# A second scan input gets its own buffer and an earlier place on GpSimd; convolution taps kept for one layer only

**Profile.** One profiled execution on the slowest core, in us unless ns is written; L12 is line 12 of the kernel. 1 busy time (PEld: TensorE's weight loads), 2 busy tenths in 40 slices (PEclk: granted clock), 3 DMA queues, 4 the chain that ended last, 5 costly groups with the idle time before them and its releaser, 6 DMA issues.

```text
span 12058.5 us, 94250 instructions
## 1 busy us (share of the span) xinstructions
PE 8904.7 (74%) x26272; PEld 2246.7 (19%) x26272; DVE 10157.8 (84%) x6020; ACT 7059.9 (59%) x10794; POOL 9743.3 (81%) x4231
## 2 busy tenths in 40 slices
PE   6876677876779667778777777787677976777746
PEld 2211111211112111212112121122111221121112
DVE  3899988899889988889888897898888888888841
ACT  4665555664556555576556765566655665557726
POOL 3799988888888988888888887888888888888830
PEclk8875566865779567778677776787677976777756
DMA  4666688566776566556675668766677656655530
GB/s 98 138 140 127 132 145 147 141 133 135 147 146 147 133 142 162 135 124 153 151 165 131 126 147 147 143 142 137 132 148 150 142 131 153 146 142 125 122 97 6
DMA packets 1781576, 1630.40 MB, mean 135 GB/s; under 512 B 1323950, under 2 KB 1325264, under 8 KB 1781052
## 3 DMA queue, kind: packets, MB, share of 16 engines
q1 hardware_dynamic: 1781052, 1624.37, 62.0%
HBM read 624.25 MB, written 194.51 MB: 68 GB/s over the span
## 4 chain that ended last, share of the span: by engine, by line
issue 24%; POOL 19%; DVE 19%; PE 19%; ACT 8%; SPq 6%; DMA 5%; DVEq 0%; POOLq 0%; ACTq 0%
POOL pr L1593 12%; DVE ps L1501 8%; DVE hs L1516 8%; POOL dur L1601 4%; PE ps L836 3%; PE ps L1001 3%; SPq L702 3%; PE ps L805 3%; POOL us L1584 2%; DVE hs L1512 2%; PE ps L988 2%; ACT dec L1255 2%; DMA sd<-y_d 1%; PE ps L963 1%; PE ps L979 1%
## 5 line engine op out<-in xcount | busy, mean ns | idle before, releaser
L1593 POOL TENSOR_TENSOR pr<-hs,crep 128x1024 f32<-128x1024 f32 x3072 | 7190.3, 2353 | 1506.3 <-DVE hs L1516 956.4
L1516 DVE TENSOR_TENSOR_SCAN hs<-dec,carry,ps 128x1024 f32<-128x1024 f32 x1728 | 4054.2, 2346 | 233.8 <-ACT dec L1255 10.3
L988 PE MATMUL ps<-sbc,selb 96*128 96x512 bf16 x4608 | 1859.3, 496 | 2013.1 <-DVE hs L1516 1292.4
L1501 DVE TENSOR_TENSOR ps<-ps,dur 128x1024 f32<-128x1024 f32 x2304 | 2788.6, 1210 | 556.2 <-PE ps L988 420.1
L1255 ACT ACTIVATE dec<-dtr,ac 128x1024 f32<-128x1024 f32 x2304 | 2611.2, 1136 | 372.1 <-DVE hs L1516 371.6
L1001 PE MATMUL ps<-pr,red 128*32 128x512 f32 x12288 | 2290.0, 828 | 79.7 <-POOL pr L1593 73.8
L1262 ACT ACTIVATE carry<-hs 128x1 f32<-128x1 f32 x2304 | 457.3, 199 | 2688.8 <-DVE hs L1516 2311.4
L1601 POOL TENSOR_TENSOR dur<-dur,brep 128x1024 f32<-128x1024 f32 x768 | 1805.9, 2351 | 124.1 <-DMA brep<-bc_d 110.4
L1512 DVE TENSOR_TENSOR_SCAN hs<-ps,carry,dur 128x1024 f32<-128x1024 f32 x576 | 1342.4, 2337 | 330.3 <-POOL dur L1601 247.9
L1516 DVE TENSOR_TENSOR_SCAN hs<-dec,zero,ps 128x1024 f32<-128x1024 f32 x576 | 1351.2, 2346 | 82.2 <-ACT dec L1255 11.0
L805 PE MATMUL ps<-xb,tapw 96*96 96x512 f32 x2304 | 1200.1, 643 | 37.9 <-ACT sd L1091 35.5
(11 more groups left out here) (220 smaller groups left out, 6883.4 us busy)
## 6 DMA issues: line engine op xcount, KB each, us to landing
dtr<-de SPq DMA_DIRECT2D x768, 512.0 KB, 8.0
dur<-us SPq DMA_DIRECT2D x768, 512.0 KB, 8.6
crep<-bc_d SPq DMA_DIRECT2D x512, 512.0 KB, 5.4
ust<-u_d SPq DMA_DIRECT2D x256, 384.0 KB, 6.7
y_d<-yst SPq DMA_DIRECT2D x768, 128.0 KB, 4.4
sd<-y_d SPq DMA_DIRECT2D x448, 192.0 KB, 5.1
brep<-bc_d SPq DMA_DIRECT2D x128, 512.0 KB, 5.8
u_d<-sd SPq DMA_DIRECT2D x64, 384.0 KB, 3.1
```

The lines of the kernel that those rows point to most:

```text
L988: mm = pe.matmul(ps[:, SLOT + 2 * (n % RS) + hf, :], selb[:, i % GT // 2, :], sbc[:, w % 2, B * hf:B * (hf + 1)], start=True, stop=True)
L1501: dve.tensor_tensor(slot(n), slot(n), dur[:, 2 * (G % 2) + i % 2, :], ALU.mult).then_inc(bu_v, 1)
L1516: dve.tensor_tensor_scan(hs[:, n % RH, :], dec[:, others(n) % RD, :], slot(n), init, ALU.mult, ALU.add).then_inc(scan_v, 1)
L1593: pool.tensor_tensor(pr[:, n % RP, :], hs[:, n % RH, :], crep[:, q, :], ALU.mult).then_inc(prod_g, 1)
```

**Starting point.**

- time, median of 3: 12069.41 us
- profiled execution: its own time / span: 12060.41 us / 12058.5 us
- VectorE busy: 10157.8 us (84%)
- GpSimd busy: 9743.3 us (81%)
- TensorE matmuls busy (weight loads beside them): 8904.7 us (74%) (2246.7 us)
- ScalarE busy: 7059.9 us (59%)
- granted TensorE clock, mean: 0.726 of full speed

**Reference program.**

```python
# x: (4, 64, 64, 96); inner width 192, 16 states, 4 scan directions
x = x + L0_conv(_gn(x), ...)     # selective scan block, layer 0
x = x + L1_conv(_gn(x), ...)     # selective scan block, layer 1
# inside both: depthwise 3x3 convolution of xz's first half, silu, then per direction
def step(h, inp):
    u_t, dt_t, B_t, C_t = inp
    h = jnp.exp(dt_t[..., None] * A) * h + (dt_t * u_t)[..., None] * B_t[:, :, None, :]
    y = jnp.einsum('bkdn,bkn->bkd', h, C_t)
    return (h, y)
...
t = t + L2_attn(_ln_t(t), ...);  t = t + L2_ffn(_ln_t(t), ...)
t = t + L3_attn(_ln_t(t), ...);  t = t + L3_ffn(_ln_t(t), ...)
```

**Change tried.**

`bup` is a new buffer of 128 x 1024. Of a group's two inputs on GpSimd the odd one (tile 7) goes to `bup` and is made right behind product 0; the even one (tile 6) stays in place and behind product 3. The scans wait for the counts in the new order. B's rows of the next window are loaded in tile 21 of the window, not in tile 1 of their own. The second `delta_u` moves from tile 18 to tile 21. To make room the folded convolution taps are kept for one layer; at each of the three changes of layer they are loaded and multiplied again.

```diff
+        bup = sb("bup", [128, T])
-        tapw = sb("tapw", [XROWS, 2 * TAPS * D])
+        tapw = sb("tapw", [XROWS, TAPS * D])
+        wx = sb("wx", [CH, 2, D])
...
             def pre(j, overlapped):                       # SyncE
+                if switched(j):
+                    sp.wait_ge(cu_p, C8 * UNITS * done.pre)
+                    sp.dma_start(tap, a[("L0_", "L1_")[l] + "conv_w"].partition_broadcast(CH)).then_inc(tap_in, 16)
...
+            load_b(0)
             load_u(1)
             for w in range(W):
...
                     if i == 1:
-                        load_b(w)
                         load_c(NQ - 1, w)
...
+                        if i == 21:
+                            load_b(w + 1)
                         if i in (19, 21, 23):
                             load_c((i - 19) // 2, w + 1)
...
+                after(pe, tap_v, switches(j))             # TensorE, before the first convolution
...
-            for l in range(2):                            # VectorE, at the start
-                for t in range(TAPS):
-                    dve.tensor_tensor(tap[:, l, t, :], wx[:, l, :], convb[:, l, t, :], ALU.mult)
+            dve.tensor_tensor(tap, tap, wx[:, 0, :].unsqueeze(1).to_broadcast([CH, TAPS, D]), ALU.mult)
...
+                        if switched(j):                   # VectorE, in pre
+                            dve.wait_ge(tap_in, 16 * switches(j))
+                            dve.tensor_tensor(tap, tap, wx[:, l, :].unsqueeze(1).to_broadcast([CH, TAPS, D]),
+                                              ALU.mult).then_inc(tap_v, 1)
...
-                    dve.wait_ge(bup_g, 2 * G + i % 2 + 1)
-                    dve.tensor_tensor_scan(hs[:, n % RH, :], slot(n), dur[:, 2 * (G % 2) + i % 2, :], init,
+                    dve.wait_ge(bup_g, 2 * G + 2 - i % 2)
+                    dve.tensor_tensor_scan(hs[:, n % RH, :], slot(n), bup[:, :] if i % 2 else dur[:, 2 * (G % 2), :], init,
...
             def input_on_pool(n):
                 w, G, j = n // NT, n // GT, n % 2
-                pool.wait_ge(bu_v, others(n - 2) + 1)
-                if n % NT == GT - 2:
+                if n % NT == GT - 1:
                     pool.wait_ge(brep_in, 16 * (w + 1))
                 v = dur[:, 2 * (G % 2) + j, :]
-                pool.tensor_tensor(v, v, brep[:, :], ALU.mult).then_inc(bup_g, 1)
+                if j:
+                    pool.wait_ge(du_in[G % 2], 32 * (G // 2 + 1))
+                    after(pool, scan_v, n - GT + 1)
+                    to = bup[:, :]
+                else:
+                    pool.wait_ge(bu_v, others(n - 2) + 1)
+                    to = v
+                pool.tensor_tensor(to, v, brep[:, :], ALU.mult).then_inc(bup_g, 1)
...
                     product(w * NT + i)
-                    if i % GT in (3, 4):
+                    if i % GT == 0:
+                        input_on_pool(w * NT + i + 7)
+                    if i % GT == 3:
                         input_on_pool(w * NT + i + 3)
-                    if w + 1 < W and i in (17, 18):
-                        delta_u(i - 17, w + 1)
+                    if w + 1 < W and i in (17, 21):
+                        delta_u((i - 17) // 4, w + 1)
```

More of the change, by code:

```diff
@@ L282, in build_program @@
         brep = sb("brep", [128, T])
+        bup = sb("bup", [128, T])
         carry = sb("carry", [128, NT])
         sd = sb("sd", [128, 4096])
-        tapw = sb("tapw", [XROWS, 2 * TAPS * D])
-        tap = tapw[0:CH, :].rearrange("p (l t d) -> p l t d", l=2, t=TAPS)
+        tapw = sb("tapw", [XROWS, TAPS * D])
+        tap = tapw[0:CH, :].rearrange("p (t d) -> p t d", t=TAPS)
+        wx = sb("wx", [CH, 2, D])
         dtw = tapw[XD:XROWS, 0:2 * K * D].rearrange("p (l k d) -> p l k d", l=2, k=K)
@@ L344, in build_program @@
         pp = sd[0:CH + 1, 3936:4032]
-        convb = dtr[0:CH, :, :].rearrange("p r t -> p (r t)")[:, 0:2 * TAPS * D].rearrange("p (l t d) -> p l t d", l=2, t=TAPS)
         durf = dur[:, :, :].rearrange("p r t -> p (r t)")
-        wx = durf[0:CH, 0:2 * D].rearrange("p (l d) -> p l d", l=2)
         selb_f = durf[0:CH, 384:896].rearrange("p (q n) -> p q n", q=NQ)
@@ L423, in build_program @@
         x_in = sem("x_in")
+        tap_in, tap_v = sem("tap_in"), sem("tap_v")
         st_v = sem("st_v")
@@ L497, in landed, with switches, switched @@
             return (one, size * (m + 1)) if overlapped else (of_lane[c % LANES], size * (c // LANES + 1))
+        def switches(j):
+            return sum(order[n][1] != order[n - 1][1] for n in range(1, j + 1))
+        def switched(j):
+            return j > 0 and order[j][1] != order[j - 1][1]
         def x_lead(job, overlapped):
@@ L517, in _ @@
                 load(wz[:, l, :], a[p + "in_w"][:, D:2 * D])
-                load(convb[:, l], a[p + "conv_w"].partition_broadcast(CH))
+                if l == 0:
+                    load(tap, a[p + "conv_w"].partition_broadcast(CH))
                 load(cb[:, l, :], a[p + "conv_b"][:, :])
@@ L804, in pre @@
                         if t < TAPS:
-                            mm = pe.matmul(bank, tap[:, l, t, h * CH:(h + 1) * CH],
+                            mm = pe.matmul(bank, tap[:, t, h * CH:(h + 1) * CH],
                                            xb[:, c * ROWS + t // 3:c * ROWS + t // 3 + ROWS, t % 3:t % 3 + SIDE],
@@ L1623, in _ @@
             run(beside(plan[NSC + 1], stages, False))
-NWEIGHTS = 2 * 12 + 2 * 8 + 11
+NWEIGHTS = 2 * 12 - 1 + 2 * 8 + 11
 SET_V, SET_G = 5, 2
```

**Forecast.** VectorE, the tightest engine in the scan stages, was taken to bound the kernel: of 360.8 us waiting for GpSimd's inputs 300 go, four tenths return, so 12069 - 180 = 11889, predicted 11890 us, range 11750 to 12040.

**After the run.** Faster: a run takes 2.4% less time than it did.

The changed kernel takes 11774.73 us (median of 4 runs, 11761.17 to 11780.08) beside 12068.14 us for the kernel before: ratio 0.9759, 95% interval 0.9732 to 0.9786, or 293 us less. The profiled execution's span is 11759.4 us, 299 us shorter.

A forecast was written before the change was run, and what follows sets the result against it.

The forecast's parts named there:

- The premise: Scan stages: VectorE is the tightest engine, 1775 of 2000 us busy, so its waits are close to the kernel's loss.
- 300 of the 360.8 us of wait: VectorE's waits for GpSimd's scan inputs, 203 places over the whole run: 300 us of them were to go.
- the return: Four tenths of the 300 us saved come back as VectorE's waits for TensorE and ScalarE, leaving 180 us gained.
- the pattern: Tile 7's input behind product 4 starts only after tile 6's scan, so the next scan stands idle 2.44 us.
- crowding the seam of two windows: Slower case: B's 512 KB and later delta_u crowd the queue, 1.5 us at 128 seams, 12111 us; slower 0.08.
- a part of the 361 us: Rows loaded in tile 21 remove most of GpSimd's 110.4 us wait; its echo is in the 360.8, not added.
- the time that GpSimd gains on VectorE early in a group: By product 3 GpSimd gains 3.6 us, so an input of 2.35 us fits behind product 0.
- the forecast of nothing: Taps: three multiplications of about 2 us cost against about 3 us saved at the start, counted as nothing.

**Why the prediction was right, and where it was not.**

The main cause of the measured 293 us: GpSimd's list had two operations of `delta_u` (2.35 us each) ahead of its two scan inputs in the third of a window's three groups of tiles, and B's rows came late for the inputs of the first group. VectorE, the busiest engine, waited 361 us for these inputs, 186 of them in the third group. With the second `delta_u` alone moved from behind product 18 to behind product 21 the kernel took 11911 us, 144 us less than the kernel before on that chip; with B's rows alone loaded in tile 21 of the window before it took 11963 us, 102 us less; with both 11818 us, 236 us less. The place of the odd input behind product 0 added 35 us, between 11810 us with the input back behind product 4 and 11775 us. The parts add up only to within some 20 us, as the kernel before itself took 12068, 12064 and 12055 us in the three sets of runs.

- The forecast was 11890 us in a range of 11750 to 12040, and faster. The range held, near its lower end: the measured gain is 293 us, the forecast one 180. The premise, that VectorE's gaps in the scan stages are close to what the kernel loses, was right: no engine's busy time fell by more than 1%, VectorE's gaps shrank by 284 us and the span by 299.
- The prediction let 300 of the 360.8 us of wait go; 313.5 went.
- The term of the sum that failed is the return: four tenths of the saved waits, 120 us, were to come back as waits for TensorE and ScalarE. VectorE's wait for TensorE's fill (B's rows, spread into PSUM for the tiles without an input from GpSimd) rose by 41 us and that for ScalarE before those scans fell by 39, from 90 to 51. Over all of VectorE's gaps 313.5 - 284 = 29 us came back, a tenth; with no return the sum would have been 12069 - 300 = 11769 us, beside 11775 measured.
- The return was not the same for every move. The later `delta_u` and the early rows together took 244 us of wait away, and the wait for the fill rose by 5. The place of the odd input, as the last move, took 73 us away, and the wait for the fill rose by 39: half came back. The fill's matmuls waited 707 us for the scans with GpSimd's inputs, as the fill needs their PSUM slot, and 583 us after the change, so the fill moved forward in part with VectorE. Why the two kinds of move differ here is open.
- The cause was put in the wrong place. The prediction credited the move of the odd input (tile 7) and took one wait of 2.44 us, behind product 4, as the pattern. That wait stood in the third group, where the second `delta_u` (2.37 us) was ahead of both inputs. In the chip's runs the move is worth 35 us once the second `delta_u` is moved, and 68 of the 73 us of wait that it then takes away stand in the first two groups. It is worth about 94 us where `delta_u` is not moved: 11963 us with the early rows alone, 11869 us with place, buffer and early rows. In the third group the two moves overlap: the place, added to the early rows, leaves 120 of 191 us of wait there, the later `delta_u`, added to the kernel before, 16 of 186, and both together 9. The buffer and the taps of one layer showed no effect of their own: 11810 us with them, 11818 us without, in both the input behind product 4. How much of the 35 us is real is not sharp: the ratios' intervals overlap (0.9732 to 0.9786 and 0.9775 to 0.9811), the runs' times don't (11761 to 11780, 11801 to 11833).
- So it is partly luck that the range held. The move that was credited gave 35 or 94 us on top of the others, and without the early rows it went with a loss of 382 us; most of the gain came from the two moves that the prediction feared or left without a term.
- The later `delta_u` was only feared, as crowding the seam of two windows (the end of one and the start of the next); it was the largest single gain. Its result is needed for the second group of the next window, many tiles later. The feared 1.5 us at each of 128 seams did not show: the idle time before the first product of B and delta*u that is put down to the transfer of `dur` is 133.0 us before and after, nearly all of it a single wait at the start of the kernel (132.6), and GpSimd's wait for C's rows went from 7.4 us to none.
- The early rows were counted as a part of the 361 us and given no term; they made 102 us where GpSimd had waited 110. In the changed kernel they are also what the place stands on: without them, everything else kept, GpSimd waited 9.1 us at each seam, VectorE 696 us for products, and the kernel took 12446 us, 382 us more than before.
- The prediction let an input behind product 0 fit into the time that GpSimd gains on VectorE early in a group, with the even input (tile 6) no later than it can bear. That held in the second group, where neither scan waits, and in the third only with the second `delta_u` gone: tile 6 then waits 9 us, with `delta_u` behind product 18 again 120 us, before the change 21.
- The taps: one multiplication of 1.96 us in place of 4.92 us at the start, and three later ones of 3.02 to 3.21 us, not 2. Their sum is 6.5 us more of VectorE's work, too little to be told from the noise, so the forecast of nothing stands.

**What to carry to other kernels.**

When an engine that is not the tightest feeds the tightest from a fixed list, the place of every small operation in that list counts: what is needed soonest goes first, and work for a later stage goes behind it. Before crediting a wait to the operation that released it, split the waits by group or stage, and read the releaser's own timeline back to its last gap: everything in that unbroken row is a suspect, and the cheapest one to move is the first to try. A share of saved waits that returns elsewhere is no constant of the kernel: here it was next to nothing for two moves together and half for the third. Whether the next engine is itself waiting for the one that gets faster gives a first idea; how much comes back was known only from the runs.

**What the runs showed that was not expected.**

The same multiplication of taps took 1955 ns at the start, where GpSimd had nothing to do, and up to 3210 ns in the middle of the scans. Line 1356 is the first, line 1409 the three later ones (durations ns min/median/max):

```profile
L1409 DVE TENSOR_TENSOR tapw<-tapw,wx x3: 3023/3206/3210, 2137.8 to 7662.9; 96x1728 f32<-96x1728 f32 x3
L1356 DVE TENSOR_TENSOR tapw<-tapw,wx x1: 1955/1955/1955, 26.9 to 26.9; 96x1728 f32<-96x1728 f32 x1
```

In the timeline of both engines the first of the slow ones starts while a product of GpSimd runs:

```profile
2136.83 2.36 POOL L1611 TENSOR_TENSOR pr<-hs,crep 128x1024 f32<-128x1024 f32 x1 [2.36 <-DVE hs L1530]
2137.79 3.21 DVE L1409 TENSOR_TENSOR tapw<-tapw,wx 96x1728 f32<-96x1728 f32 x1
```

The product ends at 2139.19, 1.40 us after the multiplication's start, and 1.40 + 1.96 = 3.36 us is near the 3.21 measured.

The second one shows the other side. Here a product of GpSimd starts while the multiplication runs, and it takes 4.06 us instead of 2.35:

```profile
5219.73 3.02 DVE L1409 TENSOR_TENSOR tapw<-tapw,wx 96x1728 f32<-96x1728 f32 x1
5220.90 4.06 POOL L1611 TENSOR_TENSOR pr<-hs,crep 128x1024 f32<-128x1024 f32 x1
```

The multiplication ends 1.85 us after the product's start, and 1.85 + 2.35 = 4.20 us is near the 4.06. In the kernel before, without such a multiplication in the scan stages, the longest product took 2.41 us. The Trainium skill, "SBUF — State Buffer", section "Who interferes with whom", says: "A DVE instruction with two SBUF inputs contends with a GpSimd instruction that reads SBUF". The trace agrees with it at both places (3.21 against 1.96 us, 4.06 against 2.35); no run isolated it. VectorE's scans and its products of B and delta*u have one of their two wide operands in PSUM, and the mean of GpSimd's product stayed at 2353 and 2354 ns before and after, although the two engines' work was put together differently.
